# Sums of the down weights made ahead: three blocks instead of two, 18 of 32 units on GpSimd before the value stage, one block cast within DRAM instead of three

## The diff under test

B11 and B22 are no longer cast within DRAM; the down stage reads them from the float32 weights with the cast in the load. Only B21 is cast within DRAM, in 16 pieces: 8 among the loads of value and output weights, 8 in the gate and up stage. The block of the fifth product, before made in the down stage as T2 - B11, is now T3 = B22 - B12, the same thing; so three sums are made ahead and stored, T1 = B12 - B11, T3 = B22 - B12 and T2 = B22 - T1. Units 0 to 17 are summed by GpSimd itself, once the keys are nearly done, in three sets of buffers, before it issues the value weights; `z_sb` becomes two buffers, since the sets lie in its second one, which ScalarE writes only when the sums are stored. Units 18 to 31 are summed by VectorE in every other step of the gate and up stage.

```diff
-          for blks in (("b11",), ("b21",), ("t2",), ("t1",), ("t2", "b11"), ("b22",), ("b21", "t2"))
+          for blks in (("b11",), ("b21",), ("t2",), ("t1",), ("t3",), ("b22",), ("b21", "t2"))
+NT_A = 18
+NT = 32
...
-        z_sb = carve(R2, BF16, 16, OWN)
+        z_sb = [carve(R2 + 16 * KB * (1 - i), BF16, 16, 512) for i in range(2)]
...
-        tb = [carve(off, BF16, 1024) for off in (R3 + 8 * KB, R0 + 110 * KB, R0 + 118 * KB)]
+        tb = [[carve(R2 + (6 * i + 2 * k) * KB, BF16, 1024) for k in range(3)] for i in range(2)]
+        tb.append([carve(R2 + 12 * KB, BF16, 1024), carve(R2 + 14 * KB, BF16, 1024),
+                   lo_f[1].bitcast(BF16)])
+        tb.append([carve(off, BF16, 1024) for off in (R3 + 8 * KB, R0 + 110 * KB, R0 + 118 * KB)])
...
+        def t_set(u):
+            return u % 3 if u < NT_A else 3
...
-            for o in range(2):
-                for k, src in enumerate((0, 2, 3)):
-                    for q in range(NQ):
-                        e.dma_start(out=w2_dram[o, k, q, :, :], in_=w2H[o, src, q, :, :]).then_inc(s_conv, 16)
+
+            def cast_b21(n):
+                e.dma_start(out=w2_dram[n // 8, n % 8, :, :], in_=w2H[n // 8, 2, n % 8, :, :]).then_inc(s_conv, 16)
+
+            def load_t(u):
+                o, q, half = u // 16, (u // 2) % 8, u % 2
+                i = t_set(u)
+                if u == 0:
+                    e.wait_ge(s_K, 28)
+                elif 3 <= u < NT_A:
+                    e.wait_ge(s_tst[i], 48 * (u // 3))
...
+                for k, src in enumerate((0, 1, 3)):
+                    e.dma_start(out=tb[i][k], in_=w2H[o, src, q, :, half * 1024:(half + 1) * 1024]
+                                ).then_inc(s_tld[i], 16)
+
+            def t_sums(u):
+                b11, b12, b22 = tb[t_set(u)]
+                e.wait_ge(s_tld[t_set(u)], 48 * (u // 3 + 1))
+                e.tensor_tensor(b11, b12, b11, ALU.subtract).then_inc(s_tb, 1)
+                e.tensor_tensor(b12, b22, b12, ALU.subtract).then_inc(s_tb, 1)
+                e.wait_ge(s_tb, 3 * u + 1)
+                e.tensor_tensor(b22, b22, b11, ALU.subtract).then_inc(s_tb, 1)
+
+            load_t(0)
+            load_t(1)
+            for u in range(NT_A):
+                if u + 2 < NT_A:
+                    load_t(u + 2)
+                t_sums(u)
...
             e.wait_ge(s_ST, 32)
             load_wv(0)
             load_wv(1)
+            for n in range(4):
+                cast_b21(n)
             e.wait_ge(s_ay, 20)
             load_wo(0)
+            cast_b21(4)
+            cast_b21(5)
             load_wo(1)
             e.wait_ge(s_ay, 24)
+            cast_b21(6)
+            cast_b21(7)
             load_wo(2)
             load_wo(3)
...
-                if m >= 2:
-                    load_t(m - 2)
-            load_t(30)
-            load_t(31)
+                if m >= 3 and m % 2 == 1 and NT_A + (m - 3) // 2 < NT:
+                    load_t(NT_A + (m - 3) // 2)
+                if m % 4 == 2:
+                    cast_b21(8 + m // 4)
...
+                if hf == 1:
+                    for k in range(3):
+                        e.wait_ge(s_tst[k], 48 * (NT_A // 3))
                 for dc in range(16):
                     e.wait_ge(s_ay, 16 * hf + dc + 1)
...
+                if m >= 3 and m % 2 == 1 and NT_A + (m - 3) // 2 < NT:
+                    t_sums(m)
                 if m >= 1:
                     combine(m - 1, 0)
                     l_out(m, 2, 11, 1, 4)
                     gated(m, 11)
-                    t_sums(m - 1)
...
             def prepare(o, s, q):
-                if s in (4, 6):
+                if s == 6:
                     w_diff(o, s, q)
```

More of the change, by code:

```diff
@@ L33 @@
 STREAM = [(o, blk, q) for o in range(2)
-          for blks in (("b11",), ("b21",), ("t2",), ("t1",), ("t2", "b11"), ("b22",), ("b21", "t2"))
+          for blks in (("b11",), ("b21",), ("t2",), ("t1",), ("t3",), ("b22",), ("b21", "t2"))
           for q in range(NQ) for blk in blks]
-SLOT_OF = [s for o in range(2) for s in range(7) for n in range(16 if s in (4, 6) else 8)]
-W2_BLOCKS = {"b11": 0, "b21": 1, "b22": 2}
+SLOT_OF = [s for o in range(2) for s in range(7) for n in range(16 if s == 6 else 8)]
+NT_A = 18
+NT = 32
 def build_program():
@@ L53, in build_program @@
     x2_dram = nc.dram_tensor("x2_scratch", [OWN, D], F32, kind="Internal").ap()
-    w2_dram = nc.dram_tensor("w2_scratch", [2, 3, 8, 128, 4 * 512], BF16, kind="Internal").ap()
-    ws_dram = nc.dram_tensor("ws_scratch", [2, 2, 8, 128, 4 * 512], BF16, kind="Internal").ap()
+    w2_dram = nc.dram_tensor("w2_scratch", [2, 8, 128, 4 * 512], BF16, kind="Internal").ap()
+    ws_dram = nc.dram_tensor("ws_scratch", [2, 3, 8, 128, 4 * 512], BF16, kind="Internal").ap()
     h1_dram = nc.dram_tensor("h1_scratch", [128, 64, 512], BF16, kind="Internal").ap()
@@ L202, in build_program @@
         s_conv = sem("s_conv")
-        s_tld = sem("s_tld")
+        s_tld = sems("s_tld", 4)
         s_tb = sem("s_tb")
-        s_tst = sem("s_tst")
+        s_tbd = sem("s_tbd")
+        s_tst = sems("s_tst", 4)
         s_w2 = sems("s_w2_", 8)
@@ L243, in stream_index @@
         def stream_index(o, s, q, blk):
-            at = 72 * o + (0, 8, 16, 24, 32, 48, 56)[s]
-            two = {4: ("t2", "b11"), 6: ("b21", "t2")}
-            return at + (2 * q + two[s].index(blk) if s in two else q)
+            at = 64 * o + 8 * s
+            return at + (2 * q + ("b21", "t2").index(blk) if s == 6 else q)
         def p_count(m, k):
@@ L263, in pool_program @@
                 load_x(jc)
-            for o in range(2):
-                for k, src in enumerate((0, 2, 3)):
-                    for q in range(NQ):
-                        e.dma_start(out=w2_dram[o, k, q, :, :], in_=w2H[o, src, q, :, :]).then_inc(s_conv, 16)
+            def cast_b21(n):
[7 more added lines that the diff above has]
+                    e.wait_ge(s_tst[i], 48 * (u // 3))
+                elif u == NT_A:
+                    e.wait_ge(s_xst[0], 48)
+                    e.wait_ge(s_xst[1], 48)
+                elif u > NT_A:
+                    e.wait_ge(s_tst[3], 48 * (u - NT_A))
+                for k, src in enumerate((0, 1, 3)):
[14 more added lines that the diff above has]
+                t_sums(u)
             def load_wv(i):
@@ L293, in pool_program @@
                 load_wv(i)
[L294 to L303, removed]
             for m in range(NA // 2):
@@ L329, in pool_program @@
                     e.wait_ge(s_lp, p_count(NM - 1, 4))
-                    e.wait_ge(s_conv, 16 * 48)
+                if n == 8:
+                    e.wait_ge(s_conv, 16 * 16)
                 if n == 16:
-                    e.wait_ge(s_tst, 32 * 32)
+                    for k in range(3):
+                        e.wait_ge(s_tst[k], 48 * (NT_A // 3))
+                    e.wait_ge(s_tst[3], 48 * (NT - NT_A))
                 if n >= 8:
@@ L335, in pool_program @@
                     s = SLOT_OF[n - 8]
-                    if s in (4, 6) and bf == "t2":
-                        e.wait_ge(s_w2t, 16 * of + (0 if s == 4 else 8) + qf_ + 1)
+                    if s == 6 and bf == "t2":
+                        e.wait_ge(s_w2t, 8 * of + qf_ + 1)
                     else:
                         e.wait_ge(s_quad, quad_count(of, s, qf_))
-                src = (w2_dram[o, W2_BLOCKS[blk], q, :, :] if blk in W2_BLOCKS
-                       else ws_dram[o, ("t1", "t2").index(blk), q, :, :])
+                src = {"b11": w2H[o, 0, q, :, :], "b22": w2H[o, 3, q, :, :], "b21": w2_dram[o, q, :, :],
+                       "t1": ws_dram[o, 0, q, :, :], "t3": ws_dram[o, 1, q, :, :],
+                       "t2": ws_dram[o, 2, q, :, :]}[blk]
                 e.dma_start(out=w2_sb[n % 8].rearrange("p c o -> p (c o)"), in_=src).then_inc(s_w2[n % 8], 16)
@@ L351, in load_xb, with store_t @@
                             in_=xT[ic, :, :]).then_inc(s_xb[ic % 3], 16)
+            def store_t(u):
+                o, q, half = u // 16, (u // 2) % 8, u % 2
+                cols = slice(half * 1024, (half + 1) * 1024)
+                i = t_set(u)
+                if u < NT_A:
+                    e.wait_ge(s_tb, 3 * u + 3)
+                else:
+                    e.wait_ge(s_tbd, 3 * (u - NT_A) + 3)
+                for k in range(3):
+                    e.dma_start(out=ws_dram[o, k, q, :, cols], in_=tb[i][k]).then_inc(s_tst[i], 16)
+            for u in range(NT_A):
+                store_t(u)
             e.wait_ge(s_ay, 32)
@@ L372, in sp_program @@
             e.wait_ge(s_y2t, 16 * NI)
[L373 to L378, removed]
             for m in range(NM):
+                if m >= 3 and m % 2 == 1 and NT_A + (m - 3) // 2 < NT:
+                    store_t(NT_A + (m - 3) // 2)
                 e.wait_ge(s_h1e, 4 * m + 2)
@@ L391, in sp_program @@
                                     in_=h1s[s][da * 64:(da + 1) * 64, 0:512]).then_inc(s_sc, 16)
-                store_t(m)
```

(33 more changed lines are left out.)

## What the kernel has to compute

```
x: (2, 4096, 2048) float32; heads 16, rank 64; hidden size of the second part H = 8192
y  = layernorm(x)
qf, kf = y @ Wq.T, y @ Wk.T                  # rank 64, the same scores for all heads
attn = softmax(qf @ kf.T)
x  = x + (attn @ (y @ Wv.T)) @ Wo.T
y2 = layernorm(x)
hidden = silu(y2 @ W1.T) * (y2 @ W3.T)       # 8192 columns
hidden = fwht(hidden)                        # Walsh-Hadamard along 8192, times 1/sqrt(8192)
out = x + hidden @ W2.T
```

## Baseline

| what | before |
|---|---|
| median of 3 runs | 1904.81 us (1903.89 to 1909.22) |
| profiled execution, its own time | 1916.53 us |
| its span, slowest core (core 5) | 1914.9 us |
| spans of the 8 cores | 1877.3 to 1914.9 us |
| TensorE busy | 1796.1 us (94%) |
| VectorE, ScalarE, GpSimd busy | 967.3, 409.1, 217.9 us |
| granted TensorE clock, mean of the cores | 0.959 to 0.983 of full speed |
| DMA from 250 to 300 us | 110 GB/s at a share of 0.99 |
| DMA from 380 to 400 us | 200 GB/s at a share of 1.00 |
| DMA from 460 to 480 us | 79 GB/s at a share of 0.47 |
| TensorE busy from 400 to 420 us | 9.14 of 20 us, clock 0.66 |

### Profiler output for the unedited kernel

The page is one execution under the profiler, slowest core; times in us unless marked ns, Lnnn a source line. Parts: engine busy times, 40 slices in busy tenths (PEclk is TensorE's granted clock), DMA queues, the critical chain, the costliest instruction groups (busy, mean ns, idle before and its releaser), DMA issues.

```text
span 1914.9 us, 25999 instructions; the slowest of 8 cores (1877.3 to 1914.9 us)
## 1 busy us (share of the span) xinstructions
PE 1796.1 (94%) x9212; PEld 810.7 (42%) x9212; DVE 967.3 (51%) x1375; ACT 409.1 (21%) x681; POOL 217.9 (11%) x408
## 2 busy tenths in 40 slices
PE   5569999969999889999999999999999999899998
PEld 5444444424444334444444444444443344344443
DVE  7994705000156646665665666666534656411453
ACT  5752031001100222222222222222213400000000
POOL 9000000000000000011101110101110012111111
PEclk9989999989999999999999999999999999999887
DMA  9999999984265798999898999999878657775475
GB/s 158 157 138 109 111 112 110 157 182 75 56 182 167 129 137 159 150 165 149 165 147 165 153 161 154 163 153 165 148 142 233 234 179 244 245 255 187 150 235 176
DMA packets 123053, 309.01 MB, mean 161 GB/s; under 512 B 28848, under 2 KB 61616, under 8 KB 110768
## 3 DMA queue, kind: packets, MB, share of 16 engines
q0 software_dynamic: 65088, 226.52, 67.5%
q1 hardware_dynamic: 52912, 72.18, 14.1%
q10 hardware_dynamic: 4928, 8.65, 1.3%
HBM read 403.77 MB, written 67.11 MB: 246 GB/s over the span
## 4 chain that ended last, share of the span: by engine, by line
PE 76%; DMA 14%; DVE 5%; issue 2%; POOL 1%; another core or an unknown queue 1%; ACT 0%; DVEq 0%; SPq 0%; POOLq 0%; ACTq 0%
PE pp L1209 28%; PE pp L1371 20%; PE pp L1127 9%; DMA arena<-w2H 8%; PE pp L1156 6%; PE pp L1171 6%; PE pp L1117 3%; DMA arena<-xT 2%; DVE bn L632 2%; DMA ws_scratch<-arena 2%; DMA arena<-ws_scratch 1%; PE pp L1275 1%; PE pp L1178 1%; PE pp L1048 1%
## 5 line engine op out<-in xcount | busy, mean ns | idle before, releaser
L1209 PE MATMUL pp<-arena 128*128 128x512 bf16 x3360 | 741.3, 381 | 14.1 <-DVE arena L789 9.2
L1209 PEld LDWEIGHTS pp<-arena 128*128 128x128 bf16 x3360 | 324.4, 98 | 415.4 <-issue 37.4
L1371 PE MATMUL pp<-arena 128*128 128x512 bf16 x1792 | 423.1, 399 | 10.0 <-DVE arena L912 5.0
L1371 PEld LDWEIGHTS pp<-arena 128*128 128x128 bf16 x1792 | 179.1, 102 | 251.4 <-issue 117.4
L1127 PE MATMUL pp<-arena 128*128 128x512 bf16 x768 | 167.8, 379 | 0.0
L1156 PE MATMUL pp<-arena 128*128 128x512 bf16 x512 | 112.2, 382 | 18.8 <-DMA arena<-wvH 18.8
L767 DVE SCALAR_TENSOR_TENSOR arena<-pp,linv,arena 128x512 f32<-128x512 f32 x32 | 24.0, 751 | 190.0 <-PE pp L1171 190.0
L1127 PEld LDWEIGHTS pp<-arena 128*128 128x128 bf16 x768 | 74.6, 98 | 91.6 <-issue 3.4
L1171 PE MATMUL pp<-arena 128*128 128x512 bf16 x512 | 110.7, 379 | 0.0
L514 ACT COPY arena<-pp 128x512 f32<-128x512 f32 x90 | 52.8, 586 | 220.7 <-PE pp L1209 220.7
L530 ACT ACTIVATE arena<-arena 128x512 bf16<-128x512 f32 x90 | 56.7, 630 | 166.2 <-DVE arena L784 166.2
(11 more groups left out here) (120 smaller groups left out, 1638.6 us busy)
## 6 DMA issues: line engine op xcount, KB each, us to landing
arena<-w_scratch POOLq DMA_DIRECT2D x80, 512.0 KB, 5.8
arena<-w1H POOLq DMA_DIRECT2D x32, 1024.0 KB, 11.3
arena<-w3H POOLq DMA_DIRECT2D x32, 1024.0 KB, 9.2
arena<-ws_scratch POOLq DMA_DIRECT2D x64, 512.0 KB, 4.8
w_scratch<-w2H POOLq DMA_DIRECT2D x48, 512.0 KB, 197.1
arena<-w2H POOLq DMA_DIRECT2D x96, 256.0 KB, 10.6
arena<-xT POOLq DMA_DIRECT2D x32, 512.0 KB, 51.6
ws_scratch<-arena SPq DMA_DIRECT2D x64, 256.0 KB, 7.0
```

Source lines behind the costliest of these rows:

```text
L1209: mm = e.matmul(dst, wts[:, c, :], mov[:, c, :], start=(k in (1, 2, 5) and c == 0), stop=(c == 7), skip_group_check=True)
L1371: mm = e.matmul(bank[bank_set(o, s) + tc], src[:, tc * 128:(tc + 1) * 128], w2_sb[n % 8][:, c, :], start=(s in (0, 1, 2, 3) and k == 0), s ...
```

## Measured

Slower: a run takes 2.6% more time than it did.

The change made the kernel slower: 1958.39 us (median of 4 runs) against 1905.69 us before (4 runs, 1903.89 to 1909.22 us). All ratios leave out runs in which one die was disturbed, here one of 2120.3 us, but the medians include them; the other three runs after took 1952.88, 1953.46 and 1963.33 us. The ratio is 1.0265, with a 95% interval of 1.0222 to 1.0307. The profiled execution after took 1963.33 us; its slowest core is core 1 with a span of 1961.6 us, the others lie from 1932.1 us on.

A forecast was written before the change was run, and what follows sets the result against it. TensorE, busy 94% of the span, was taken as the bound, so only its waits and what delays it could move. 1904.8 - 15 - 5 - 2 = 1883 us, range 1868 to 1924 us.

The forecast's parts named there:

- GpSimd's sums would be done near 300 us: Attention and value stage: sums, store and issues in series, about 10 us a unit; 18 units end near 300 us.
- the value weights would arrive when wanted, 15 us gained: Attention and value stage: value weights land near 392 us, when wanted, gaining about 15 of TensorE's 18.5 us wait.
- The way to slower: Early sums end near 345 us, delaying ScalarE's attention output; TensorE stops some 25 us; about 1922 us; slower 0.28.
- Gate and up stage, 5 us: Gate and up stage: fewer sums on VectorE (42, not 64) and earlier loads take 5 us off TensorE's 9.2 us wait.
- Down stage, 2 us: Down stage: half the differences on loaded blocks go, taking 2 us off TensorE's 5.0 us wait for them.

## Review

### Why the prediction was wrong

**Main cause.** The kernel after is slower because TensorE stands still for 65 to 88 us, from about 320 us on, for ScalarE's copies of the second half of the attention output. They go into the buffers in which GpSimd makes its early sums, and the last of these sums ended at 378.5 us on the slowest core and was in DRAM at 406.8 us. With the 18 early units left out the kernel took 1871.4 us instead of 1958.4 us (85 us by the ratios to the kernel before, 0.9817 and 1.0265). With only the order on GpSimd changed, the sums of a unit ahead of the issue of a later unit's loads, it took 1903.4 us (ratio 0.9977, 55 us less).

**That GpSimd's sums would be done near 300 us: wrong, and this is the step that failed.** I put a unit at about 10 us: three sums of 1.4 us, 4 us for the store, 1.6 us of issue. The form of the sum was right, a series of these three on one engine; the terms for the sums and for the store were too small. A sum took 2.1 us; that is 6.3 instead of 4.2 us a unit. The wait for the stores was 6.9 us in the mean instead of 4 us: one store landed in 4.5 us in the median of that stretch, where I had gone by 2.4 us from the end of the kernel before. The issue term was right, 1.6 us, but for one issue that took 14.0 us. The first sum began at 125.1 us and not at 118 us. From 125.1 to 378.5 us a unit took 14.1 us, so the last of the 18 ended 78 us later than forecast. The price of a sum was the guess in it: I took VectorE's rate for float32, 685 ns for 512 columns, for GpSimd's rate with bf16. The Trainium skill's "GPSIMD Engine Reference", section 3.1, gives 4.5 us for 2048 float32 elements. Halved, as an estimate, this was 2.2 us for 1024; the trace agrees with 2.10 to 2.17 us for 1024 in bf16 (one sum of 2.56 us aside). The sentence stood beside the forecast, and the sum went by 1.4 us all the same.

**That the value weights would arrive when wanted, 15 us gained: wrong as a forecast, right as a mechanism.** I held that with the 48 casts out of the way, and the sums over by 300 us, the weights would land as TensorE came to them. Without the casts ahead of them the wait did fall, from 18.4 to 8.2 us on core 1, and to 4.5 to 9.0 us with no early units at all. But the first weights were issued 86 us later than before (378.5 against 292.8 us on core 1), and in this kernel the wait is short only because TensorE itself came late. The queued transfers needed about 110 us, not 90: the first weights were issued at 378.5 us, and the third piece, issued at 439.8 us behind 14 other transfers, was awaited until 489.6 us. In every kernel run after the change this stretch is 105 to 117 us. With the weights queued only behind the last store it was 108.3 us on core 5, though the third piece was issued 32 us behind the first there and not 61 us; so the transfers ahead set it and not its own issue.

**The way to slower: named, but a third of its size.** I gave slower 28%, and for it 25 us of stop, with sums ending near 345 us, and 1922 us. The stop began at 322 us, as stated, but lasted 65 to 88 us. The sum was priced right there (three times 0.69 us, 2.1 us); the unit of 13 us was too short by the one slow issue and by part of the store wait, the start was 7 us late, and the price of the last store was missing. This store took 27.3 us; 8 casts and 6 weight loads were issued behind the last sum and ran beside it. Had those waited, the kernel would have gained little or nothing: with the weights queued only behind the store the stop was 58.6 us, the wait for the weights 34.5 us, and the time 1952.4 us, within the spread of the kernel after (ratios 1.0253 and 1.0265).

**Gate and up stage, 5 us: right in kind, too small.** The stage with its tail took 809 to 812 us instead of 820 to 829 us. Before, VectorE sat idle for 133.9 us (core 5) waiting for the loads of its sums, since each load waited for the store of the last unit and each sum for the load just issued; TensorE paid 6.8 us of it at the up products and 6.4 us at the tail's transforms on core 1. The wait at the up products differs much between the cores: 9.2 us on core 5, from which I forecast, but 0.6 to 2.5 us on four of the eight; the one in the tail is 3.3 to 7.4 us on all. After, the waits of VectorE in this stage are for TensorE and ScalarE, but for 3.3 us, and TensorE waits 4.7 us in all from the first gate product to the end of the tail. What was missed is the tail, where the last sums stood in the way as well: on core 1 VectorE waited 12.2 us there for the load of a unit, ahead of the work that TensorE waited for.

**Down stage, 2 us: did not come.** Half of the differences on loaded blocks are gone, but TensorE waits as long for the rest: 3.7 to 8.7 us on the eight cores, where it was 2.7 to 7.3 us for all. The stage takes 424 to 431 us before (but for two cores at a lower clock) and 426 to 436 us after. VectorE in turn waits ahead of these differences for the loads of T2, 25 to 32 us in all after and 25 to 31 us before. Whether this is why nothing was gained was not tested.

### What to carry to other kernels

Work moved to an idle engine is paid twice if that engine also issues the DMAs that come next: ask when its last instruction ends, and what stands in the queue behind it. Where a loop on one engine waits for a store, does its sums and issues loads, write down each as a term of the series and put the wait behind independent work; here this swap of two lines was worth 55 us. Run the kernel without the moved work as well: it shows what is left to gain, here another 30 us. A buffer borrowed from a later stage is a deadline, and the margin is to be priced with the slowest transfer of the chain, next to all that will be queued beside it.

### What the runs showed of the hardware

GpSimd's work and VectorE's normalizations get in each other's way. An issue of three DMAs takes 1.6 us, but 14.0 us (from 139.8 to 153.8 us) while VectorE ran 30 normalizations of 128x2048 bf16 back to back; in the kernel that held GpSimd until they were done it took 1.62 us again. Not every issue is held. In the kernel with the loads behind the sums (core 2), where the normalizations ran from 127.9 to 173.3 us, one was done in 2.0 us and a later one, of two DMAs, took 7.6 us, again until they were over:

```profile
144.15 1.97 POOL L288 DMA_DIRECT2D arena<-w2H  x3 [4.50 <-DMA ws_scratch<-arena]
166.35 7.59 POOL L288 DMA_DIRECT2D arena<-w2H  x2 [5.91 <-DMA ws_scratch<-lo]
```

What decides it was not tested. It goes the other way too. The normalizations of the kernel after and of the one with the loads behind the sums, VectorE's timeline (start, duration, what):

```profile
128.03 24.58 DVE L684 TENSOR_SCALAR arena<-arena,mv,rstd 128x2048 bf16<-128x2048 bf16 x30
```

```profile
127.88 45.41 DVE L684 TENSOR_SCALAR arena<-arena,mv,rstd 128x2048 bf16<-128x2048 bf16 x30
```

Before, with nothing on GpSimd, the same 30 took 21.77 us and the longest of them 0.81 us. In the second kernel GpSimd summed three more units in that time than in the first; single normalizations took up to 8.1 us, and TensorE waited 9 to 12 us for them in all. The Trainium skill's "SBUF — State Buffer" (section "Who interferes with whom") states that VectorE in a two-port mode and GpSimd contend for a shared pair of ports, and that the one that issues first has it for its whole instruction, while the other fully blocks. The traces show blocking in both directions. They show more than one instruction's worth: a normalization that takes 0.80 us alone lasted 8.1 us, over three GpSimd sums of 2.1 us, and the issue of 14.0 us was held over some 17 normalizations. The runs do not show the port itself.

With 14 transfers queued at the same time a 256 KB store took 27.3 us; beside one unit's loads it takes 4.5 us in the median (160 to 280 us, core 1), and with nothing queued behind it the last one took 5.8 us.
